# Softplus series of a decoder kernel on VectorE instead of GpSimd, and two first taps ahead of two silus

### What is the reference?

```python
def mamba2_mixer(u, in_proj_w, conv_w, conv_b, dt_bias, A_log, D, ssm_norm_w, out_proj_w):
    zxbcdt = jnp.einsum('bld,ed->ble', u, in_proj_w)
    z, xBC, dt = jnp.split(zxbcdt, [D_INNER, D_INNER + CONV_DIM], axis=-1)
    conv = jax.lax.conv_general_dilated(xBC_t, conv_w[:, None, :], ...)   # 4 taps, depthwise
    xBC = jax.nn.silu(jnp.transpose(conv, (0, 2, 1)) + conv_b)
    x, Bm, Cm = jnp.split(xBC, [D_INNER, D_INNER + NGROUPS * D_STATE], axis=-1)
    dt = jax.nn.softplus(dt + dt_bias)
    A = -jnp.exp(A_log)
    dA = jnp.exp(dt * A)
    def step(h, inputs):
        dA_t, dt_t, B_t, x_t, C_t = inputs
        h = h * dA_t[:, :, None, None] + jnp.einsum('bh,bn,bhp->bhpn', dt_t, B_t, x_t)
        return (h, jnp.einsum('bhpn,bn->bhp', h, C_t))
    ...
```

### Which lines change?

The series moves from GpSimd to VectorE, directly behind the ratio and ahead of the last block's second convolution pair (`convolve(i, 1)`). GpSimd's thirteen operations (the square of s, the first two coefficients, five times a multiplication and an addition, and the product with s) turn into eight on VectorE: the square, the first two coefficients, one multiplication, and five fused steps of add and multiply, of which the last multiplies by s itself. GpSimd waits for the eleventh count of `dt_ratio`. In ScalarE's program, the first taps of the last block's third pair are made ahead of the two silus of its second pair.

```diff
@@ softplus, GpSimd
-                pool.wait_ge(dt_ratio, 3)
-                chained(nc.gpsimd.tensor_tensor(sp_p, sp_s, sp_s, ALU.mult))
-                chained(nc.gpsimd.tensor_scalar(sp_q, sp_p, 2.0 / 13, 2.0 / 11, ALU.mult, ALU.add))
-                for odd in (9, 7, 5, 3, 1):
-                    chained(nc.gpsimd.tensor_tensor(sp_q, sp_q, sp_p, ALU.mult))
-                    chained(nc.gpsimd.tensor_scalar(sp_q, sp_q, 2.0 / odd, 1.0, ALU.add, ALU.mult))
-                chained(nc.gpsimd.tensor_tensor(sp_q, sp_q, sp_s, ALU.mult))
+                pool.wait_ge(dt_ratio, 11)
                 chained(nc.gpsimd.tensor_tensor(v, v, sp_q, ALU.add))
@@ the last block, ScalarE
             nc.scalar.copy(later_half, later_pair).then_inc(pairs_ready, 1)
+            start_pair(i, 2)
             silu(i, 2), silu(i, 3)
-            start_pair(i, 2)
             drain_tokens(i, 1), drain_tokens(i, 2)
@@ ratio, VectorE
                 nc.vector.tensor_tensor(sp_s, sp_s, sp_u, ALU.mult).then_inc(dt_ratio, 1)
+                dve.wait_ge(dt_ratio, 3)
+                nc.vector.tensor_tensor(sp_p, sp_s, sp_s, ALU.mult).then_inc(dt_ratio, 1)
+                dve.wait_ge(dt_ratio, 4)
+                nc.vector.tensor_scalar(sp_q, sp_p, 2.0 / 13, 2.0 / 11, ALU.mult, ALU.add).then_inc(dt_ratio, 1)
+                dve.wait_ge(dt_ratio, 5)
+                nc.vector.tensor_tensor(sp_q, sp_q, sp_p, ALU.mult).then_inc(dt_ratio, 1)
+                for k, odd in enumerate((9, 7, 5, 3, 1)):
+                    dve.wait_ge(dt_ratio, 6 + k)
+                    nc.vector.scalar_tensor_tensor(sp_q, sp_q, 2.0 / odd, sp_s if odd == 1 else sp_p, ALU.add, ALU.mult) \
+                        .then_inc(dt_ratio, 1)
```

### What did one profiled run look like?

One profiled execution on the slowest core, in us unless ns is written; L12 is line 12 of the kernel. 1 busy time (PEld: TensorE's weight loads), 2 busy tenths in 40 slices (PEclk: granted clock), 3 DMA queues, 4 the chain that ended last, 5 costly groups with the idle time before them and its releaser, 6 DMA issues.

```text
span 534.9 us, 9151 instructions
## 1 busy us (share of the span) xinstructions
PE 501.4 (94%) x3158; PEld 433.9 (81%) x3158; DVE 371.8 (69%) x754; ACT 299.0 (56%) x670; POOL 220.5 (41%) x239
## 2 busy tenths in 40 slices
PE   8999998799997989999999996999999999999994
PEld 5878787577885778797988875999899889898984
DVE  5768857599999988658646698788687354646334
ACT  5886557777876978625233575666556341414130
POOL 1451024888796965735323460002500042525151
PEclk9999999999999999999999997999799999999998
DMA  8200521100000006100000000000000000101011
GB/s 310 69 2 2 63 40 33 77 2 0 0 1 2 1 1 234 43 2 0 1 1 1 1 2 0 0 2 1 1 2 1 1 1 1 40 0 40 1 40 39
DMA packets 12355, 14.17 MB, mean 26 GB/s; under 512 B 5530, under 2 KB 10394, under 8 KB 12058
## 3 DMA queue, kind: packets, MB, share of 16 engines
q1 hardware_dynamic: 12314, 13.64, 8.2%
HBM read 10.74 MB, written 2.26 MB: 24 GB/s over the span
## 4 chain that ended last, share of the span: by engine, by line
PE 71%; DVE 12%; ACT 8%; POOL 5%; issue 3%; DMA 1%; SPq 0%; POOLq 0%; DVEq 0%; ACTq 0%
PE psum L1683 51%; PE psum L2039 7%; PE psum L1908 4%; PE psum L2026 3%; DVE q_pairs L1543 2%; PE psum L1852 1%; PE psum L1724 1%; DVE stream L1464 1%; DMA wide<-in_win 1%; ACT work L830 1%; PE psum L1920 1%; DVE late L1566 1%; DVE work L1324 1%; POOL act_low L765 1%; ACT work L890 1%
## 5 line engine op out<-in xcount | busy, mean ns | idle before, releaser
L765 POOL TENSOR_TENSOR act_low<-late,act_high 128x512 fp32r<-128x512 f32 x44 | 57.8, 1317 | 95.9 <-ACT act_high L1066 95.9
L1058 ACT ACTIVATE late<-psum 128x512 f32<-128x512 f32 (+1 forms) x48 | 28.6, 596 | 77.0 <-PE psum L1683 77.0
L1478 DVE TENSOR_TENSOR late<-late,psum 128x512 f32<-128x512 f32 x44 | 30.0, 685 | 38.6 <-PE psum L1683 32.6
L1066 ACT CAST act_high<-late 128x512 fp32r<-128x512 f32 (+1 forms) x48 | 29.5, 615 | 34.0 <-PE psum L1683 24.6
L1263 DVE SCALAR_TENSOR_TENSOR work<-psum,vec,work 128x509 f32<-128x509 f32 (+2 forms) x72 | 48.2, 738 | 0.0
L1148 ACT ACTIVATE prob<-prob 128x616 f32<-128x616 f32 x32 | 23.0, 718 | 31.8 <-DVE prob L1570 31.8
L2039 PEld LDWEIGHTS psum<-values,probT 128*128 128x128 f32 (+1 forms) x320 | 37.5, 194 | 3.3 <-ACT probT L1141 3.3
L2039 PE MATMUL psum<-values,probT 128*128 128x51 f32 (+2 forms) x320 | 38.9, 279 | 0.5 <-ACT probT L1141 0.5
L1908 PEld LDWEIGHTS psum<-work 128*128 128x128 f32 x256 | 30.5, 192 | 9.5 <-DVE work L1389 7.4
L1683 PE MATMUL psum<-hT_high,ffn_gu_high 128*128 128x512 f32 x96 | 37.8, 394 | 0.0
L1683 PE MATMUL psum<-hT_high,ffn_gu_low 128*128 128x512 f32 x96 | 37.5, 391 | 0.0
(11 more groups left out here) (240 smaller groups left out, 1579.9 us busy)
## 6 DMA issues: line engine op xcount, KB each, us to landing
stream<-in_x SPq DMA_DIRECT2D x4, 512.0 KB, 7.9
ffn_gu<-in_ffn_gu SPq DMA_DIRECT2D x1, 1536.0 KB, 9.4
out<-late SPq DMA_DIRECT2D x3, 512.0 KB, 2.9
mlp_gu<-in_mlp_gu SPq DMA_DIRECT2D x1, 1408.0 KB, 6.2
wide<-in_win SPq DMA_DIRECT2D x1, 768.0 KB, 5.8
mlp_down<-in_mlp_down SPq DMA_DIRECT2D x1, 768.0 KB, 4.2
ffn_down<-in_ffn_down SPq DMA_DIRECT2D x1, 768.0 KB, 11.1
keys<-keys SPq DMA_DIRECT2D x4, 154.0 KB
```

Source lines behind the costliest of these rows:

```text
L765: nc.gpsimd.tensor_tensor(act_low[:, m, :], act[:, m % 2, :], act_high[:, m, :].bitcast(f32), ALU.subtract).then_inc(p.act_ready, 1)
L1058: nc.scalar.activation(silu_gate[0:rows, m % 2, :], bank(2 + 2 * (m % 2))[0:rows], ACT.Silu) \
L1066: nc.scalar.copy(act_high[0:rows, m, :], act[0:rows, m % 2, :]).then_inc(p.act_high_ready, 1)
L1478: nc.vector.tensor_tensor(act[:, m % 2, :], silu_gate[:, m % 2, :], bank(3 + 2 * (m % 2)), ALU.mult) \
```

### How fast was the old version?

| | us |
|---|---|
| median of 3 runs | 534.28 |
| lowest, highest | 533.64, 535.38 |
| the profiled execution's own time | 536.63 |
| its span in the trace | 534.9 |
| TensorE busy | 501.4 (94%) |
| VectorE busy | 371.8 (69%) |
| ScalarE busy | 299.0 (56%) |
| GpSimd busy | 220.5 (41%) |

### Did it help?

Change in run time: +0.47%.

The changed kernel took 538.51 us (median of 20 runs, 535.88 to 539.79), the kernel before in the same rounds 535.25 us (533.51 to 536.97). The ratio is 1.0047, with a 95% interval of 1.0033 to 1.0061: slower, by some 2.5 us (1.8 to 3.3); the two medians alone differ by 3.26. The direction was forecast, the time lies outside the range of 534.4 to 537.2 us, and the outcome given the highest chance, within 0.3%, did not come. The profiled execution took 539.79 us, with a span of 538.1 us.

A forecast was written before the change was run, and what follows sets the result against it. It took the chain into the scan, through TensorE's transposes and fillers to the pair products, as the bound: 2.7 us of delay less 1.3 of slack adds 1.4 us, giving 535.7 us, range 534.4 to 537.2.

The forecast's parts named there:

- the outcome given the highest chance, within 0.3%: Whole kernel: time within 0.3% of the kernel before, chance 0.50; slower by over 0.3% had 0.43, faster 0.07.
- GpSimd's chain ends last before the change, by 1.30 us.: Before the pair products: TensorE, done with transposes and fillers, had only 1.30 us left to wait for GpSimd.
- The eight VectorE operations take 2.7 us.: Series on VectorE behind the ratio: eight 128x128 operations take an estimated 2.7 us, ending near 91.9 us.
- log_decay comes 3.5 us earlier and this gain isn't used.: GpSimd's chain: log_decay ends near 94.5 us, 3.5 us earlier; passing through in part would give about 532 us.
- The delay on the path is 2.7 less 1.3, that is 1.4 us.: Taps, silus, transposes delayed 2.7 us, less 1.3 of TensorE's wait: pair products start 1.4 us later, near 99.5 us.
- If TensorE's clock falls in the wait, it costs more.: Ahead of the transposes: TensorE's wait grows from 2.14 to nearly 5 us; a clock fall there costs more, unsized.
- ScalarE's reordering, which makes the third pair's first taps before two silus, keeps the last taps off the path and wins nothing back.: Third pair: moved first taps fill VectorE's 1.44 us idle, so last taps end only about 1.3 us later, off path.

### Why the prediction had the direction right and the size wrong

The main cause of the loss is the place of the series in VectorE's order: eight operations ahead of the taps on which two silus and TensorE's transposes wait. In the profiled executions this delays the start of the scan loop by 2.88 us, in two parts. About 1.0 us is the plain delay. The other 1.9 us is TensorE's clock, which fell from 1.00 to 0.50 in the longer wait, so that the transposes and the filler matmuls behind it (matmuls whose result nobody uses), now on the path, ran more slowly. With the idle stretch filled by ten more such fillers and all else as in the changed kernel, the clock stayed at 1.00 and the loop started only 0.97 us later than before: the difference of 1.91 us is the clock's part.

Step by step:

- *GpSimd's chain ends last before the change, by 1.30 us.* Right. Measured as a slack it was 1.47 us: with the idle stretch filled, and so at full clock, the transposes came 2.54 us later than before and the pair products behind them (the products that lead into the scan) 1.07 us.
- *The eight VectorE operations take 2.7 us.* They took 2.43 us, some 0.32 us from one fused operation to the next. The taps were delayed by 2.54 us. Nearly right.
- *log_decay comes 3.5 us earlier and this gain isn't used.* Right: its last part started at 94.22 us instead of 97.56, which is 3.5 us earlier counted from VectorE's reciprocal, and GpSimd then idled for 8.05 us. With the delay put into the kernel before and the series left on GpSimd, log_decay was ready at 97.8 us and still waited 4.8 us for TensorE.
- *The delay on the path is 2.7 less 1.3, that is 1.4 us.* The form of the sum was right and both terms a little off: with the idle stretch filled, at full clock, 2.54 less 1.47 is 1.07 us at the pair products, and 0.97 us at the loop's start.
- *If TensorE's clock falls in the wait, it costs more.* This step failed. The prediction saw TensorE's wait grow from 2.14 to nearly 5 us (4.64 was measured), named the clock as a risk, and put nothing for it in the sum. It is the largest term, 1.9 us. The transposes went from 1.31 to 1.97 us and the five fillers from 2.32 to 3.62, and the granted clock of 84 to 98 us from 1.00 to 0.84. With both measured terms, 1.0 + 1.9 = 2.9 us, the time from the 534.28 us that the prediction started from would have been 537.2. Not all of the miss is this step: the median of 538.51 us lies 2.8 us above the 535.7 forecast, and 0.97 of that is the kernel before, whose median in the same rounds was 535.25. The measured ratio of 1.0047 on the old start gives 536.8 us.
- *ScalarE's reordering, which makes the third pair's first taps before two silus, keeps the last taps off the path and wins nothing back.* Right where it was tried. The reordering alone in the kernel before moved the loop's start by 0.02 us; undone in the changed kernel, with the clock low in both, it left the start within 0.27 us. What it does in the changed kernel at full clock, where the taps would come later and the pair products earlier, was not tried.

The Trainium skill bears on the failed step. The page "TensorE: Matmul & The Clock Gate", section "What's actually happening", says that the low clock is the engine's default and that activity releases it. This case's traces agree: the same five fillers took 2.32 us in the kernel before and 3.62 us behind the idle stretch of 4.64 us, and 2.32 us again once that stretch had work in it. The same section says that the point at which the clock changes varies between runs of one kernel. No run here has two traces of one kernel; the nearest are two kernels in which TensorE has the same program. In both it idled 2.81 us at the same place, and the granted clock of 84 to 98 us was 1.00 with the first taps moved alone, and 0.88 with the series put behind the taps.

Two variants of the changed kernel were cheaper than it. With the series behind the taps and the mask, the loop started 1.9 us earlier than in the changed kernel, though still 1.0 us later than before; without the five fillers between the transposes and the pair products, it started 2.5 us earlier than in the changed kernel, 0.37 us later than before. Neither was measured as faster than before, with ratios of 1.0009 (0.9977 to 1.0041) and 1.0004 (0.9977 to 1.0031). The loop started later than before in every variant that has the series on VectorE.

What stays open is how often the clock falls in this wait, and when. It fell in all four profiled executions with an idle stretch of over 4.6 us ahead of the transposes, but not at the same point: in the changed kernel it was at 0.50 from 94.0 us, before the transposes (95.99), and with the first taps put back, or without the five fillers, only from 96.5 us, after the transposes had begun (95.73 and 95.76). Over all executions, the measured loss of about 2.5 us lies between the 1.0 us of a full clock and the 2.9 us of the fallen one, nearer to the latter, and the fastest of 20 executions took 2.37 us more than the fastest of the kernel before (535.88 and 533.51), which speaks for a fall in most or all of them without showing it. In the attention and the last FFN the clock falls at varying places in every kernel, and from the first reduction of scores to the end the profiled executions took between 212.2 and 215.3 us, so that whole times add a spread of their own. That also leaves open whether ScalarE's reordering costs anything there: with it undone the ratio was 1.0022 (1.0003 to 1.0041) instead of 1.0047 (1.0033 to 1.0061).

### What carries over to other kernels?

Before work goes to an engine that is ahead of its limit, look at what stands behind it in that engine's order: the operations that it delays may be the ones for which the next engine waits, and what decided here was the slack there (1.47 us), not the time saved on the relieved engine (3.5 us). Where such a delay stretches an idle time of TensorE, put a price of a fallen clock on everything that follows up to its recovery into the sum as a term, and read it from the instructions behind the wait; here it was twice the part of the delay that reached the path. Fillers kept the clock up when they stood in the idle stretch, ahead of the work that was waited for; behind it, once nothing else was waited for, they stood on the path for 3.45 us, and without them the loop started 2.51 us earlier.

### What did the runs show of the hardware?

Eight small VectorE operations (128x128, fp32) took 2.43 us in the changed kernel, where GpSimd idled, and 3.40 us in the kernel before with eight such operations added, where GpSimd ran its own 128x128 operations beside them. The five fused ones took 1.59 and 2.36 us, and a single one 0.29 and 0.34 to 0.52 us. The tile that they wrote was another one in the slower case, so that the two runs differ in more than GpSimd's work. The Trainium skill's page "Advanced Engine Details and Errata", section "Miscellaneous Facts", says that GpSimd shares a read and a write interface with VectorE and conflicts with its instructions that run in a 2-port performance mode or have two SBUF inputs. The trace agrees for the fused operations, which have two SBUF inputs. The one operation with a single tile as input slowed down as well, from 0.23 to 0.31 us; no trace here shows in which mode it ran. The convolution taps, which read one of their inputs from PSUM, took 4.02 us for six beside GpSimd's series in the kernel before, and 4.02 us beside an idle GpSimd in the changed one (the third pair, from 96.52 us).

The price of the fallen clock varied: the five fillers took 3.62, 3.54 and 4.47 us in three executions with idle stretches of 4.64, 4.67 and 5.65 us ahead of the transposes (the changed kernel, the same with the first taps put back, and the kernel before with eight idle operations added), against 2.32 at full clock. In the last of them, whose fillers started at 98.36 us and whose pair products started at 102.62, the clock was 0.50 up to 102.5 us, so that nearly all of them ran at 1.2 GHz; in the others it was back at 1.00 by 100.5 and 100.0 us, before the pair products (101.20 and 100.67).
